# A graph-attention and transformer kernel rebuilt: W times a on TensorE, a plain fp32 graph product, fp32 scores in four row groups, and half of the copies of turned p on VectorE

## The diff under test

The whole program is rearranged; the tiles, the two layers and the three fp32r products for q, k and v stay.

- x is loaded by unit for units 0 and 1, by pair after that. W, adj and beta come on ScalarE's DMA queue, `a` as a 4 x 128 tile on GpSimd's.
- W times a: TensorE turns W (4 turns) and a (1 turn), and multiplies them (4 small products).
- Graph product: h0 stays fp32 (one copy out of PSUM, no high and low part), and h0 times W is 2 fp32 products per unit instead of 6 fp32r ones.
- beta and the inverse sum go into p0 ahead of its turn (`p0_scale`), with a plain copy of the turned p0 on ScalarE. ELU plus residual becomes two VectorE operations, `fold` and `middle_x`; the missing -1 is taken off ln_beta. GpSimd's addition of x is gone; GpSimd instead makes `inv_rep`.
- Scores: q and k stay fp32, with no parts, no spreading and no stacking DMA. A head's scores are one fp32 product of 32 rows, in row group r, with the four groups writing four PSUM banks. All heads of a unit have one semaphore; the masks of the next unit wait for the exponentials of the whole unit before.
- p and turned p have 4 buffers instead of 2; half (j = 1) of the copies of turned p run on VectorE. The last two units take the standard deviation by ScalarE's square root.
- All five lists are in a new order.

```diff
+        banks = ctx.enter_context(nc.psum_tensor("banks", [P, 8, 512], F32))
...
+        S = ((2, 3, 6, 7), (2, 3, 6, 7), (2, 3, 6, 7), (2, 3, 6, 7), (2, 3, 6, 7), (2, 3, 6, 7), (2, 3, 6, 7), (2, 3, 6, 7))
+        PT = ((0, 5), (1, 0), (1, 0), (1, 0), (5, 1), (4, 0), (0, 1), (1, 5))
+        INV = (1, 5, 5, 5, 0, 1, 1, 1)
...
+            for u in range(PAIR):
+                sp.dma_start(unit(xs, u), x_dram[:, u, :]).then_inc(x_loaded[u], 16)
+            for g in range(1, NG):
                 sp.dma_start(xs[g][:, :].rearrange("p (b d) -> p b d", d=D),
-                             x_dram[:, g * PAIR:(g + 1) * PAIR, :]).then_inc(x_loaded[g], 16)
...
+            def w_turn():
+                pe.wait_ge(ident_ready, 1)
+                pe.wait_ge(w_loaded, 16)
+                for f in range(C):
+                    for c in range(C):
+                        mm = pe.transpose(banks[:, WT, f * D + c * P:f * D + (c + 1) * P], wx[:, c, f * P:(f + 1) * P], ident[:, :])
+                mm.then_inc(w_turned, 1)
...
+            def wa_product():
+                pe.wait_ge(wt_ready, 1)
+                pe.wait_ge(a_t_ready, 1)
+                for c in range(C):
+                    for f in range(C):
+                        mm = pe.matmul(banks[:, WA, 8 + 2 * c:10 + 2 * c], wt[:, f, c * P:(c + 1) * P],
+                                       a_t[:, :].rearrange("p (k f) -> p f k", f=C)[:, f, :], start=(f == 0), stop=(f == C - 1))
+                mm.then_inc(wa_done, 1)
...
+            def gat_product(u):
+                pe.wait_ge(h0_ready, u + 1)
+                if u == 0:
+                    pe.wait_ge(wx_ready, 1)
+                for c in range(C):
+                    mm = pe.matmul(banks[:, HW[u], 0:DS], h0[u // PAIR][:, u % PAIR, c, :], wx[:, c, :], start=(c == 0), stop=(c == C - 1))
+                mm.then_inc(hw_done, 1)
...
-            def gat_product(g, b):
-                u = g * PAIR + b
-                pe.wait_ge(h0_lo_ready, g + 1)
-                if u == 0:
-                    pe.wait_ge(wx_ready, 1)
-                h, w = (h_hi[g], h_lo[g]), (wx_hi, wx_lo)
-                three_products(HW[u][:, 0:DS], lambda i, c: h[i][:, c, b * N:(b + 1) * N],
-                               lambda j, c: w[j][:, c, :]).then_inc(hw_done, 1)
...
-                g, b = u // PAIR, u % PAIR
-                w = u * C + c
-                tok = slice(b * N, (b + 1) * N)
-                if g == 0:
-                    pe.wait_ge(k_hi_spread, 1)
-                    pe.wait_ge(k_lo_spread, 1)
-                    pe.wait_ge(q_lo_ready, 1)
-                else:
-                    pe.wait_ge(stack_landed[g], 16 * 3 * HC)
-                if w == 0:
+            def mask_product(u):
+                if u == 0:
                     pe.wait_ge(mask_ready, 1)
-                if u:
-                    pe.wait_ge(p_ready, w - C + 1)
-                pe.matmul(att[c][:, :, :], ident_bf[:, :], mask_add[:, :].unsqueeze(1).broadcast_to([P, HC, N]),
-                          start=True, stop=False, skip_group_check=True)
-                if g == 0:
-                    for q_part, k_part in ((1, 0), (0, 1), (0, 0)):
-                        mm = pe.matmul(att[c][:, :, :], qk[g][:, q_part, c, tok], k_spread[:, k_part, :, c, tok],
-                                       start=False, stop=(q_part == k_part), skip_group_check=True)
-                else:
-                    for h in range(HC):
-                        mm = pe.matmul(att[c][:, h, :], stack[g % 2][0:STACK, 0, h, c, tok], stack[g % 2][0:STACK, 1, h, c, tok],
-                                       start=False, stop=True, skip_group_check=True)
+                    pe.wait_ge(ident_ready, 2)
+                for r in range(HC):
+                    pe.matmul(banks[:, S[u][r], 0:C * N], ident_bf[:, :], mask_add[:, :].unsqueeze(1).broadcast_to([P, C, N]),
+                              start=True, stop=False, skip_group_check=True)
+            def scores(u):
+                g, tok = u // PAIR, slice(u % PAIR * N, (u % PAIR + 1) * N)
+                pe.wait_ge(q_ready, g + 1)
+                pe.wait_ge(k_ready, g + 1)
+                for c in range(C):
+                    for r in range(HC):
+                        mm = pe.matmul(banks[:, S[u][r], c * N:(c + 1) * N], q[g][r * HD:(r + 1) * HD, c, tok],
+                                       k[g][r * HD:(r + 1) * HD, c, tok], start=False, stop=True, skip_group_check=True)
                 mm.then_inc(scores_done, 1)
...
+            def p_turn(u, j):
+                pe.wait_ge(p_ready, u * 2 + j + 1)
+                for i in range(HC):
+                    mm = pe.transpose(banks[:, PT[u][j], i * N:(i + 1) * N], p[u % NBUF][:, j * HC + i, :], ident[:, :])
                 mm.then_inc(p_turned, 1)
...
-            def h0_low(g):
-                dve.wait_ge(h0_hi_ready, g + 1)
-                rest(flat(h_lo[g]), Z0[g], flat(h_hi[g]).bitcast(F32), ALU.max, 0.0).then_inc(h0_lo_ready, 1)
...
-            def exp_minus_1(g):
-                dve.wait_ge(exp_ready, g + 1)
-                dve.tensor_scalar(exp_h[g][:, :], exp_h[g][:, :], 1.0, 1.0, ALU.min, ALU.subtract).then_inc(exp_m1_ready, 1)
-            def elu(g):
-                dve.wait_ge(exp_m1_ready, g + 1)
-                for b in range(PAIR):
-                    cols = slice(b * D, (b + 1) * D)
-                    ins = dve.scalar_tensor_tensor(out=x1[g][:, cols], in0=ATT0[g][:, cols], scalar=inv_sum0[g][:, b:b + 1],
-                                                   in1=exp_h[g][:, cols], op0=ALU.mult, op1=ALU.max)
-                ins.then_inc(elu_ready, 1)
...
+            def p0_scale(u):
+                g, b = u // PAIR, u % PAIR
+                dve.wait_ge(inv0_ready, u + 1)
+                if u == 0:
+                    dve.wait_ge(beta_ready, 1)
+                dve.scalar_tensor_tensor(out=p0[g][:, b, :], in0=p0[g][:, b, :], scalar=inv_sum0[g][:, b:b + 1], in1=beta_ident[:, :],
+                                         op0=ALU.mult, op1=ALU.add).then_inc(p0_scaled, 1)
+            def fold(u, n):
+                dve.wait_ge(exp_ready, u + n)
+                dve.scalar_tensor_tensor(out=unit(exp_h, u, n), in0=unit(exp_h, u, n), scalar=1.0, in1=unit(xs, u, n),
+                                         op0=ALU.min, op1=ALU.add).then_inc(fold_ready, n)
+            def middle_x(u, n):
+                dve.wait_ge(fold_ready, u + n)
+                dve.scalar_tensor_tensor(out=unit(x1, u, n), in0=banks[:, ATT0[u], (u % PAIR) * D:(u % PAIR + n) * D], scalar=0.0,
+                                         in1=unit(exp_h, u, n), op0=ALU.max, op1=ALU.add).then_inc(x1_ready, n)
...
+            def k_copy(g):
+                dve.wait_ge(k_done, g + 1)
+                dve.tensor_copy(flat(k[g]), banks[:, K[g], :]).then_inc(k_ready, 1)
+            def p_t_copy(u, j):
+                dve.wait_ge(p_turned, u * 2 + j + 1)
+                if u >= NBUF:
+                    dve.wait_ge(av_done, u - NBUF + 1)
+                dve.tensor_copy(p_t[u % NBUF][:, j * HC:(j + 1) * HC, :].rearrange("p h n -> p (h n)"),
+                                banks[:, PT[u][j], :]).then_inc(p_t_dve_ready, 1)
...
+            def maxima(u, j):
+                g, b = u // PAIR, u % PAIR
+                dve.wait_ge(scores_done, u + 1)
+                lo, hi = S[u][2 * j:2 * j + 2]
+                dve.tensor_reduce(neg_max[g][:, b, 2 * j:2 * j + 2, :],
+                                  banks[:, lo:hi + 1:hi - lo, 0:C * N].rearrange("p r (c n) -> p r c n", c=C),
+                                  AX_X, ALU.max, negate=True).then_inc(max_ready, 1)
...
-            def middle_x(g):
-                pool.wait_ge(elu_ready, g + 1)
-                pool.tensor_tensor(x1[g][:, :], x1[g][:, :], xs[g][:, :], ALU.add).then_inc(x1_ready, 1)
...
+            def inverse_rep(u):
+                g, b = u // PAIR, u % PAIR
+                pool.wait_ge(inv_ready, u + 1)
+                pool.tensor_copy(inv_rep[g][:, b, :, :, :],
+                                inv_sum[g][:, b, :, :].rearrange("p r c -> p c r").unsqueeze(3).broadcast_to([P, C, HC, HD])).then_inc(inv_rep_ready, 1)
```

More of the change, by code:

```diff
@@ L116, in gat_transformer @@
         o_t = per_group("o_t", [P, PAIR, C * N])
[L117 removed]
+        res = z
         y = exp_h
[L121 to L126, removed]
@@ L237, in _ @@
+            for u in range(B):
+                store(u)
             sp.wait_ge(out_stored, 16 * B)
@@ new lines, in _ @@
+            pe.wait_ge(h0_ready, 4)
+            keep_warm(2, 2)
+            gat_product(2)
+            pe.wait_ge(e0_ready, 2)
+            gat_product(3)
+            p0_turn(0, 1)
+            z0_turn(4, 2)
+            z0_turn(6, 2)
+            att0(0, 1)
+            s2_turn(2)
+            p0_turn(1, 1)
+            s2_turn(3)
+            pe.wait_ge(h0_ready, 6)
+            keep_warm(1, 1)
+            gat_product(4)
+            att0(1, 1)
```

(175 more changed lines are left out.)

1159 lines of the change are left out of this document (517 added, 642 removed).

## The computation

```python
h = maximum(layernorm(x), 0)                       # x: (64, 128, 256)
h = h @ W                                          # W: (256, 256)
e = leaky_relu(h @ a1 [:, :, None] + h @ a2 [:, None, :], 0.2) * adj
x = x + elu(softmax(e) @ h + beta * h)             # end of the graph layer
h = maximum(layernorm(x), 0)
q, k, v = split(h @ w_qkv)                         # 8 heads of 32
attn = softmax(where(adj == 0, -inf, q @ k.T * 32 ** -0.5))
o = (attn @ v) @ w_proj + b_proj
x = x + o + layernorm(o) * ln_gamma + ln_beta
```

## The kernel as it stood

| | before |
|---|---|
| time, median of 3 (lowest to highest) | 99.32 us (99.29 to 100.59) |
| span of the profiled execution, slowest core (all cores) | 98.4 us (94.2 to 98.4) |
| busy: TensorE, VectorE, ScalarE, GpSimd | 83%, 73%, 59%, 49% |
| chain that ended last: TensorE, VectorE, DMA, ScalarE | 59%, 17%, 9%, 6% |
| exponentials of the 8-head softmax, ScalarE | 64, 22.8 us busy |
| copies of turned p, ScalarE | 16 of 615 ns, 9.7 us |
| split of the turned first layer, VectorE `h_lo` | 681 ns each |
| maxima of the 8-head softmax, VectorE | 16 of 684 ns, 10.9 us |
| transfers that stack q and k | 36, 64.0 KB each |

### Profiler output for the unedited kernel

One profiled execution on the slowest core, in us unless ns is written; L12 is line 12 of the kernel. 1 busy time (PEld: TensorE's weight loads), 2 busy tenths in 40 slices (PEclk: granted clock), 3 DMA queues, 4 the chain that ended last, 5 costly groups with the idle time before them and its releaser, 6 DMA issues.

```text
span 98.4 us, 1944 instructions; the slowest of 8 cores (94.2 to 98.4 us)
## 1 busy us (share of the span) xinstructions
PE 81.2 (83%) x609; PEld 62.0 (63%) x609; DVE 72.1 (73%) x187; ACT 57.6 (59%) x208; POOL 47.9 (49%) x91
## 2 busy tenths in 40 slices
PE   5967009993595989989999999999999999999720
PEld 1313009772494936889788898976778777677400
DVE  4700696589969998999996936368879586779781
ACT  5000137552083455635479989989989989976100
POOL 6180057999005383944975800000329884727930
PEclk9999955699759999999999999999999999999998
DMA  1488994000000000000014424433443103010131
GB/s 21 120 155 284 294 211 127 0 0 0 0 0 0 10 0 0 3 0 3 0 38 103 103 57 106 106 86 81 107 107 87 53 3 105 2 53 3 57 109 53
DMA packets 6854, 6.52 MB, mean 66 GB/s; under 512 B 1051, under 2 KB 6588, under 8 KB 6844
## 3 DMA queue, kind: packets, MB, share of 16 engines
q1 hardware_dynamic: 6844, 6.39, 24.8%
HBM read 2.98 MB, written 1.05 MB: 41 GB/s over the span
## 4 chain that ended last, share of the span: by engine, by line
PE 59%; DVE 17%; DMA 9%; ACT 6%; SPq 3%; issue 2%; POOLq 1%; POOL 0%; DVEq 0%
PE bank L246 17%; DMA xs<-in_x_dram 9%; PE bank L390 9%; PE att_t L358 8%; DVE beta_sum L780 5%; PE bank L369 5%; PE att L338 4%; PE bank L288 4%; PE att L348 3%; PE att L343 3%; DVE h_lo L752 3%; PE bank L388 3%; ACT p L590 2%; PE bank L253 2%; PE bank L378 2%
## 5 line engine op out<-in xcount | busy, mean ns | idle before, releaser
L628 ACT ACTIVATE p<-att,neg_max 128x128 f32<-128x128 f32 x64 | 22.8, 381 | 1.2 <-DVE neg_max L844 1.2
L1038 POOL TENSOR_TENSOR var_eps<-moments,eps 128x2 f32<-128x2 f32 (+1 forms) x16 | 3.5, 220 | 38.1 <-DVE moments L865 21.1
L844 DVE TENSOR_REDUCE neg_max<-att 128x4 f32<-128x512 f32 x16 | 10.9, 684 | 4.7 <-PE att L348 4.6
L628 ACT ACTIVATION_READ_ACCUMULATOR p<-att,neg_max 128x1 f32 x64 | 14.1, 220 | 0.0
L246 PE MATMUL bank<-wx_hi,h_lo 128*128 128x258 f32 x16 | 6.0, 376 | 6.5 <-DVE h_lo L752 6.3
L396 PE MATMUL att<-warm 128*128 128x512 bf16 x29 | 9.8, 476 | 1.2 <-DVE warm L890 1.2
L1044 POOL TENSOR_TENSOR rstd<-var_eps,minus_half 128x2 f32<-128x2 f32 (+1 forms) x16 | 10.4, 651 | 0.6
L637 ACT ACTIVATE p_t<-att_t 128x512 f32<-128x512 f32 x16 | 9.7, 615 | 1.6 <-PE att_t L358 1.1
L358 PE MATMUL att_t<-ident,p 128*128 128x128 f32 x64 | 9.7, 277 | 0.0
L246 PE MATMUL bank<-h_hi,wq_lo 128*128 128x256 f32 x32 | 9.7, 302 | 0.0
L390 PE MATMUL bank<-wp,o_t 128*128 128x256 f32 x32 | 9.0, 405 | 0.0
(11 more groups left out here) (93 smaller groups left out, 234.6 us busy)
## 6 DMA issues: line engine op xcount, KB each, us to landing
stack<-qk SPq DMA_DIRECT2D x36, 64.0 KB, 2.0
xs<-in_x_dram SPq DMA_DIRECT2D x4, 256.0 KB, 9.4
out_dram<-exp_h SPq DMA_DIRECT2D x8, 128.0 KB, 1.7
wq<-in_L_gnn_w_qkv_dram SPq DMA_DIRECT2D x1, 768.0 KB, 10.6
a_rows<-in_L_gnn_a_dram SPq DMA_DIRECT2D x2, 128.0 KB, 5.5
wx<-in_L_gnn_W_dram SPq DMA_DIRECT2D x1, 256.0 KB, 5.9
wp<-in_L_gnn_w_proj_dram SPq DMA_DIRECT2D x1, 256.0 KB
lnb<-in_L_gnn_ln_beta_dram SPq DMA_DIRECT2D x1, 128.0 KB
```

The lines of the kernel that those rows point to most:

```text
L628: ins = act.activation(p[u % 2][:, hh, :], att[c][:, h, :], ACT.Exp, bias=neg_max[g][:, b, hh:hh + 1], accum_out=sums[g][:, b, hh:hh + 1])
L844: dve.tensor_reduce(neg_max[g][:, b, c * HC:(c + 1) * HC], att[c][:, :, :], AX_X, ALU.max, negate=True).then_inc(max_ready, 1)
```

## Measured

The kernel now needs 6.5% less time.

| | before | changed |
|---|---|---|
| time, median (lowest to highest), same chip | 99.72 us (99.29 to 100.59) | 93.73 us (93.06 to 94.80) |
| ratio, 95% interval | | 0.935 (0.928 to 0.942) |
| span of the profiled execution, slowest core (all cores) | 98.4 us (94.2 to 98.4) | 93.0 us (88.9 to 93.0) |
| first q or k product starts, middle of the 8 cores (all cores) | 36.5 us (34.3 to 38.4) | 30.1 us (28.6 to 32.8) |
| from there to the end of the span | 59.9 to 60.0 us in each core | 60.1 to 60.4 us in each core |

The changed kernel is 6.5% faster. The ratio is taken from the undisturbed executions of both kernels and the medians from all, so it isn't their quotient.

The account below looks back on a forecast made before the run. The prediction took TensorE, without idle time from about 45 to 92 us, as the second half's limit, and placed the gain in the graph layer, a chain with VectorE busiest: 99.3 - 8 + 1 - 1 = 91.3 us, range 87.5 to 96.5.

Parts of the forecast that it names:

- 5 to 7 us on VectorE: Graph layer: VectorE's dropped work, less its added scalings and residual, leaves 5 to 7 us less ahead of the first k product.
- The wait for x shortens by 3 us, since W times a leaves VectorE's list: Start of the graph layer: the wait for x, until 12.2 us before, shortens by some 3 us.
- VectorE loses the 1.4 us operations on beta, 5.7 us: Graph layer: VectorE no longer does the 1.4 us operations on beta, 5.7 us in all.
- The fp32 graph product costs TensorE 2.5 us more, partly in idle time: Graph layer: fp32 product 1.06 us against 0.75 for six fp32r ones, 2.5 us more in all, partly in idle time.
- TensorE without idle time is the limit of the second half: From about 45 to 92 us TensorE has no idle time and is the first limit; its work hardly changes.
- From there to the end it still needs 56 us: From the first q or k product, 38.3 us before, to the end TensorE still needs about 56 us.
- The 1 us that the scores of units 0 and 1 should save: Scores of units 0 and 1, spread before, cost TensorE about 1 us less as fp32 products.
- the 1 us of gaps: Second half: single-buffered scores may leave 1 us of gaps.
- Half of the copies of turned p leave ScalarE, a second limit, not the first: Second half: moving half of these copies off ScalarE, busy for 90%, removes a second limit, not the first.
- The way to a slower kernel: Second half: row groups don't run side by side, scores 1.7 us a unit, not 0.57; 9 us more, 101 us; slower: 0.07.

## Looking back

### Why the prediction was right, and where its steps were not

**The main cause.** The changed kernel is 6.5% faster because its graph layer ends sooner: the first q or k product starts at 30.1 instead of 36.5 us in the middle of the cores, 6.4 us earlier (5.5 us in the slowest core), and from there both kernels need 60 us. Some 2 to 3 us of it are a hold that shrank: in the kernel before, VectorE stands still for 3.0 to 3.6 us in every core while GpSimd subtracts the high parts of the qkv weights in one operation; in the changed kernel it is three operations, and seven of eight cores are held for at most 1.5 us at a time. With that subtraction left out the kernel before takes 0.955 of its time, 4.4 us less, and the changed one 0.920 instead of 0.935, 1.5 us less by the ratios and 2.4 us by the first product. Cutting it in three pieces alone took the kernel before to 0.979. The larger part, 3.5 us by the ratios and 4.4 by the first product, remains with the hold gone from both, and which part of the redesign gives it is not shown. The nearest to an answer is the fp32 graph product: put alone in the kernel before, it brought the first q or k product from 36.5 to 32.3 us in its profiled execution, and the middle core's span from 94.5 to 96.5 us down to 92.2 to 94.4 in all five executions, but the slowest core's time clearly only in one of the five. W times a on TensorE with the new loads gave nothing alone, and the new beta and ELU alone a loss. The clock goes with the gain: in the window of 12 to 32 us the mean granted clock is 0.74 to 0.91 in the cores of the kernel before, and after the change 1.00 in six of eight and 0.91 in two.

**The forecast of 91.3 us, faster.** The direction and the place were right; by the ratio, the measured time is 92.9 us beside the forecast's 99.3. It took the first q or k product of the slowest core, at 38.3 us, and expected it 7 to 9 us earlier, at about 30; in the slowest core it came at 32.8 us, 5.5 us earlier. Its own terms, 3 us of an earlier start and 5 to 7 us on VectorE against 2.5 us more on TensorE, add up to 5.5 to 7.5 us if all of the 2.5 count, so 8 was the upper side. Several of the steps behind it do not hold, as told below; that the sum came near is in part luck.

**"The wait for x shortens by 3 us, since W times a leaves VectorE's list."** The first graph product did move, from 13.3 to 9.8 us in the middle of the cores. But W times a on TensorE with the new loads, put alone in the kernel before, gave a ratio of 1.001 (0.996 to 1.007), so as a gain of its own this term is not there in the old order. The fp32 graph product alone, which needs no high and low parts ahead of it, brought the first graph product to 11.0 us.

**"VectorE loses the 1.4 us operations on beta, 5.7 us."** Misread. The mean of 1,415 ns hid durations of 0.22 to 2.99 us. The long one was a wait for GpSimd's weight subtraction, and one of 1.33 us a wait for its addition of x. A held operation doesn't take its time along when it is removed: with beta and ELU rewritten alone, another operation was held for 3.8 us in the slowest core, and the kernel took 1.044. What the redesign did gain was a shorter hold, which the forecast had not named.

**"The fp32 graph product costs TensorE 2.5 us more, partly in idle time."** Too much. A unit takes 0.87 us at full clock (4 records, 1.74 us for two units) where six fp32r records of 0.12 us take 0.74: some 0.13 us more a unit, about 1 us for all eight. The forecast took 1.06 us from another fp32 product. What the exchange is worth as a whole stays open for the slowest core: alone it took 94.8 us in one execution and 97.9 to 100.8 us in four.

**"TensorE without idle time is the limit of the second half."** Wrong for the changed kernel as long as the products of q, k and v last, up to about 61 us. With one of three fp32r products left out TensorE had 5.8 us less to do, and the stretch shortened by only 0.4 to 0.9 us; a unit still took 5.0 us against 5.2. TensorE's 15.0 busy us of the 15 from 45 to 60 us were work that fitted in beside the loop of scores, maxima and exponentials. For the last 30 us, and for the kernel before, the limit was not tried.

**"From there to the end it still needs 56 us."** It was 60.0 us in the kernel before already (98.4 us less 38.4) and 60.1 to 60.4 after; the 56 us don't enter the sum, which starts from 99.3. The 1 us that the scores of units 0 and 1 should save and the 1 us of gaps cancel in the forecast, and neither shows in the length of the stretch.

**"Half of the copies of turned p leave ScalarE, a second limit, not the first."** With all of them back on ScalarE in the new order the stretch took 9.3 us more, in waits and not in work: ScalarE was busy for 10.2 of 15 us, as in the changed kernel. Presumably it is their place in the list that costs; another place was not tried.

**Row groups.** The way to a slower kernel, four row groups one after the other at 1.7 us a unit, did not occur: a unit's 16 records take 0.66 us, where 0.57 were expected. (Its 101 us should have been 100.3: 91.3 and 9.)

### What to carry to other kernels

A VectorE operation whose mean time is far above that of its size can be a wait: look at its shortest and its longest duration (0.22 and 2.99 us here), and at what GpSimd does at that moment. Cut a long GpSimd operation that reads SBUF (in three pieces: 0.979), or put it where VectorE reads PSUM, since such operations ran at their usual 0.60 us for two beside it; and count its cost above its length if TensorE runs idle behind it. And a TensorE that is busy all the time may still not be the limit: leave a third of its work out and see whether the time moves.

### What the runs showed of the hardware beyond what was expected

- Three GpSimd operations back to back are not always three short holds. In one core of eight of the changed kernel VectorE waited 3.64 us through all of them (3.72 us); in the kernel before with three pieces no core had a hold over 1.5 us, and in core 0 VectorE got in between and met the next piece (1.48 and 1.12 us).
- The hold costs more than it lasts: 4.4 us for 3.0 to 3.6. In the slowest core TensorE, idle for 2.74 us, then took 1.77 us for four records that take 1.03 us when all are at the higher clock of 2.4 GHz; the mean granted clock from 20 to 32 us was 0.86 in that core, and 1.00 without the subtraction.
- What is held has its inputs in SBUF: the bias's subtraction of 256 numbers, the operation on beta, the leaky ReLU (1.5 us instead of 0.4), the scaling of p0. Two operations with one input in PSUM took 0.61 us together in the middle of the weight subtraction, as elsewhere. The page SBUF — State Buffer of the Trainium skill, "Who interferes with whom", names two inputs in SBUF as one such condition; the leaky ReLU and the scaling, each with two, agree.
